# First join: the first feed-forward pairs' sums and copies and VectorE's slots moved; end: the last batch with slots and banks of its own

### Which function is being tuned?

```python
# layer 0
attn = jax.nn.softmax(scores, axis=-1)
out = out + jnp.einsum('bhij,bhjd->bhid', attn * mask, v_r)        # for each relation r
x = _ln(src + attn_out, g1, beta1)
ff = jax.nn.gelu(x @ W1 + b1, approximate=False) @ W2 + b2
x = _ln(x + ff, g2, beta2)
# layer 1
e = jnp.where(e >= 0, e, ALPHA * e)
attn = jax.nn.softmax(jnp.where(adj[:, None] > 0, e, NEG), axis=-1)
h = jnp.einsum('whqk,whkd->whqd', attn, v)
out = _layernorm(h, g1, b1)
out = jnp.concatenate([out, features], axis=-1) @ Wffn.T
out = _layernorm(out, g2, b2)
return out + features
```

### What was edited?

At the first join, ScalarE's and VectorE's 16-bit copies of the first pair's input move from its slot 1 to slot 3. GpSimd's sum of input and bias (`xb`) for the first two pairs moves to the pipeline step in which the first pair's products run: slot 4 for the first pair, slot 7 for the second. VectorE runs each of its feed-forward slots one slot later, until slot 32, where it runs two and is level again. At the end, the last batch has a table of slots of its own; its heads are turned into the first score bank, its normed rows into the second and its product goes into the projection bank, so it does not wait for the batch before it. Its residual rows get their shift added on GpSimd ahead of time, and its scaling and last sum (two passes in place of three) run on VectorE in place of GpSimd. In the batch before it the second norm is applied one slot earlier and scaled two slots earlier. The product with the features (`out_x`) of the last batch no longer waits for its normed rows, and is issued ahead of them.

```diff
--- before
+++ after
@@ -1636,12 +1636,29 @@
     STEPS_TAIL = AT["store"] // H
+    LAST = {"sums1": 38, "turn_sum": 39, "evac": 38, "turn_heads": 39, "rinv": 40, "hs": 40, "stats0": 40, "out_x": 40, "z1": 41,
+            "turn_z": 41, "hh": 42, "res": 42, "hl": 43, "out": 43, "y": 44, "stats1": 44, "z": 45, "affine": 46, "store": 48}
+
+    SECOND_LAST = {"z": 51, "affine": 51}
+
+    def is_last(b):
+
+        return number(b) == B - 1
...
+        if stage_name in LAST:
+            b = back(t, LAST[stage_name] // H)
+            if LAST[stage_name] % H == h and exists(b) and is_last(b):
+                return b
+        if stage_name in SECOND_LAST:
+            b = back(t, SECOND_LAST[stage_name] // H)
+            if SECOND_LAST[stage_name] % H == h and exists(b) and number(b) == B - 2:
+                return b
         at = AT[stage_name]
         b = back(t, at // H)
-        return b if at % H == h and exists(b) else None
+        special = (stage_name in LAST and is_last(b)) or (stage_name in SECOND_LAST and number(b) == B - 2)
+        return b if at % H == h and exists(b) and not special else None
...
@@ -1657,6 +1674,13 @@
+
+    def values_due(t, h):
+
+        half = half_due(t, h, "values")
+        if half and is_last(half[0]) and half[1] >= 2:
+            return [half, (half[0], 3)] if half[1] == 2 else []
+        return [half] if half else []
...
@@ -1743,6 +1767,18 @@
+
+        def heads_of(b):
+
+            return banks["score0"] if is_last(b) else back_bank
+
+        def turned_of(b):
+
+            return banks["score1"] if is_last(b) else back_bank
+
+        def out_of(b):
+
+            return proj if is_last(b) else back_bank
...
@@ -1800,6 +1836,8 @@
         affine = sem("affine")
+        res_raised = sem("res_raised")
+        last_affine = sem("last_affine")
...
@@ -1872,7 +1910,10 @@
                     if bo := due(t, h, "store"):
-                        sp.wait_ge(affine, count(bo, AFF, AFF))
+                        if is_last(bo):
+                            sp.wait_ge(last_affine, 2)
+                        else:
+                            sp.wait_ge(affine, count(bo, AFF, AFF))
                         sp.dma_start(rows(x_out, bo), z_out[:, bo[1] % 2]).then_inc(out_stored[bo[1] % 2], 16)
...
@@ -1925,7 +1966,7 @@
                             act.wait_ge(out_done, n)
-                        nc.scalar.activation(hh[:].rearrange("p c n -> p (c n)"), back_bank[:], ACT.Copy).then_inc(hh_ready, 1)
+                        nc.scalar.activation(hh[:].rearrange("p c n -> p (c n)"), turned_of(bf)[:], ACT.Copy).then_inc(hh_ready, 1)
                     if bg := due(t, h, "z"):
...
@@ -1998,6 +2039,10 @@
                         nc.gpsimd.tensor_tensor(half_sum[:, 2 * k:2 * k + 2], pair[:, :, 0:N], pair[:, :, N:2 * N], ALU.add).then_inc(half_done, 1)
+                    if number(t) == B - 1 + LAST["stats1"] // H and h == LAST["stats1"] % H:
+                        i = (B - 1) % 2
+                        pool.wait_ge(res_loaded[i], past["res_loaded"] + B // 2 * 16)
+                        nc.gpsimd.tensor_tensor(res[:, i], res[:, i], vrow[:, 1:2].to_broadcast([P, NT, D]), ALU.add).then_inc(res_raised, 1)
                     if bg := due(t, h, "stats0"):
...
@@ -2009,7 +2054,8 @@
                                                 ALU.subtract).then_inc(far_ready, 1)
-                    if bz := due(t, h, "affine"):
+                    bz = due(t, h, "affine")
+                    if bz and not is_last(bz):
                         i = bz[1] % 2
...
@@ -2052,7 +2098,7 @@
                         dve.wait_ge(hh_ready, count(bf, 1, 1))
-                        nc.vector.tensor_tensor(hl[:].rearrange("p c n -> p (c n)"), back_bank[:], hh[:].rearrange("p c n -> p (c n)"),
+                        nc.vector.tensor_tensor(hl[:].rearrange("p c n -> p (c n)"), turned_of(bf)[:], hh[:].rearrange("p c n -> p (c n)"),
                                                 ALU.subtract).then_inc(hl_ready, 1)
...
@@ -2064,7 +2110,7 @@
                             dve.wait_ge(z_ready, n)
-                        nc.vector.tensor_tensor(y[:, i], back_bank[:].rearrange("p (t n) -> p t n", t=NT),
+                        nc.vector.tensor_tensor(y[:, i], out_of(bg)[:].rearrange("p (t n) -> p t n", t=NT),
                                                 out_row[:].unsqueeze(1).to_broadcast([P, NT, D]), ALU.add).then_inc(y_ready, 1)
...
@@ -2129,7 +2175,7 @@
                         nc.vector.tensor_tensor(hs[:, i].rearrange("p t (h d) -> p (t h) d", h=H),
-                                                back_bank[:].rearrange("p (th d) -> p th d", d=DH),
+                                                heads_of(bv)[:].rearrange("p (th d) -> p th d", d=DH),
                                                 rinv[:].rearrange("p t c a -> p (t c a)").unsqueeze(2).to_broadcast([P, NT * H, DH]),
...
@@ -2155,6 +2201,15 @@
                         norm_stats(bg, 1, y[:, bg[1] % 2], y_ready)
+                    bz = due(t, h, "affine")
+                    if bz and is_last(bz):
+                        i = bz[1] % 2
+                        dve.wait_ge(z_ready, count(bz, 1, 1))
+                        nc.vector.tensor_tensor(z[:, i], z[:, i], vrow[:, 0:1].to_broadcast([P, NT, D]), ALU.mult).then_inc(last_affine, 1)
+                        dve.wait_ge(last_affine, 1)
+                        dve.wait_ge(res_raised, 1)
+                        dve.wait_ge(out_stored[i], past["out_stored"] + uses(back(bz, 2), 2) * 16)
+                        nc.vector.tensor_tensor(z_out[:, i], z[:, i], res[:, i], ALU.add).then_inc(last_affine, 1)
...
@@ -2240,15 +2295,17 @@
                         pe.wait_ge(heads_out, past["heads_out"] + count(bv, 1, 1))
+                        if is_last(bv):
+                            pe.wait_ge(max_done, B * H)
                         if exists(back(bv, -4)):
...
                             pe.wait_ge(max_low, past["max_low"] + count(back(bv, -2), 1, 1))
-                        elif (n := after(back(bv, 1), 1, 1)) is not None:
-                            pe.wait_ge(y_ready, n)
+                        elif not is_last(bv):
+                            pe.wait_ge(y_ready, count(back(bv, 1), 1, 1))
                         for it in range(NT):
                             for c in range(DC):
-                                last = nc.tensor.transpose(back_bank[:, it * D + c * P:it * D + (c + 1) * P],
+                                last = nc.tensor.transpose(heads_of(bv)[:, it * D + c * P:it * D + (c + 1) * P],
                                                            heads_sb[:, c, it * P:(it + 1) * P], ident[:])
...
@@ -2256,13 +2313,15 @@
                             for tt in range(NT):
-                                last = nc.tensor.transpose(back_bank[:, c * N + tt * P:c * N + (tt + 1) * P], z1[:, tt, c * P:(c + 1) * P], ident[:])
+                                last = nc.tensor.transpose(turned_of(bg)[:, c * N + tt * P:c * N + (tt + 1) * P], z1[:, tt, c * P:(c + 1) * P], ident[:])
                         last.then_inc(z_turned, 1)
                     if bf := due(t, h, "out"):
+                        if is_last(bf):
+                            pe.wait_ge(hl_ready, B)
                         for tt in range(NT):
...
                             for d in range(DC):
-                                last = three(back_bank[:, tt * D:(tt + 1) * D], hh[:, d, nodes], hl[:, d, nodes], wo[:, 0, d], wo[:, 1, d],
+                                last = three(out_of(bf)[:, tt * D:(tt + 1) * D], hh[:, d, nodes], hl[:, d, nodes], wo[:, 0, d], wo[:, 1, d],
                                              False, tt == NT - 1 and d == DC - 1)
...
@@ -2283,8 +2342,7 @@
                         last.then_inc(counted, 1)
-                    if half := half_due(t, h, "values"):
-                        bv, k = half
+                    for bv, k in values_due(t, h):
                         c, jt = k // 2, k % 2
...
@@ -2309,19 +2367,22 @@
                             last.then_inc(sums_done, 1)
-                    if bf := due(t, h, "out_x"):
-                        r = bf[1]
-                        pe.wait_ge(hl_ready, count(bf, 1, 1))
-                        for tt in range(NT):
-                            nodes = slice(tt * P, (tt + 1) * P)
-                            for d in range(DC):
-                                three(back_bank[:, tt * D:(tt + 1) * D], xh[r][:, d, nodes], xl[r][:, d, nodes], wf[:, 0, d], wf[:, 1, d],
-                                      tt == 0 and d == 0, False)
                     if bv := due(t, h, "turn_sum"):
...
                         last.then_inc(sums_turned, 1)
+                    if bf := due(t, h, "out_x"):
+                        r = bf[1]
+                        if is_last(bf):
+                            pe.wait_ge(v_ready, past["v_ready"] + B)
+                        else:
```

(35 more changed lines are left out.)

### What did one profiled run look like?

The page is one execution under the profiler, slowest core; times in us unless marked ns, Lnnn a source line. Parts: engine busy times, 40 slices in busy tenths (PEclk is TensorE's granted clock), DMA queues, the critical chain, the costliest instruction groups (busy, mean ns, idle before and its releaser), DMA issues.

```text
span 3117.4 us, 75377 instructions
## 1 busy us (share of the span) xinstructions
PE 3014.1 (97%) x27909; PEld 2052.1 (66%) x27909; DVE 2487.2 (80%) x6763; ACT 1998.1 (64%) x3703; POOL 1673.0 (54%) x1512
## 2 busy tenths in 40 slices
PE   7999999999999989999999999999999999999994
PEld 4666666666666656666666667777777777777773
DVE  5888888888888876666666668888888888888882
ACT  4666665666666555666666657777777777777773
POOL 2555555555555553434344444666666666666664
PEclk9999999999999999999999999999999999999997
DMA  5445444444444432332323234444444444444430
GB/s 165 139 137 154 131 139 132 144 134 140 138 131 141 133 113 80 68 82 75 82 68 82 68 122 131 140 144 141 139 142 143 142 141 137 137 137 137 143 124 30
DMA packets 360385, 382.56 MB, mean 123 GB/s; under 512 B 101312, under 2 KB 268864, under 8 KB 360000
## 3 DMA queue, kind: packets, MB, share of 16 engines
q1 hardware_dynamic: 358848, 376.04, 39.4%
q10 hardware_dynamic: 1152, 1.52, 0.2%
HBM read 242.16 MB, written 118.49 MB: 116 GB/s over the span
## 4 chain that ended last, share of the span: by engine, by line
PE 74%; POOL 8%; DVE 7%; issue 7%; ACT 2%; DMA 1%; SPq 0%; POOLq 0%; DVEq 0%; ACTq 0%
PE bank_down L2300 4%; PE bank_pairs L2179 4%; PE bank_score L1581 4%; PE bank_down L2583 3%; PE bank_down L2585 3%; PE bank_down L2584 3%; PE bank_pairs L2583 3%; PE bank_pairs L2584 3%; PE bank_pairs L2182 3%; PE bank_pairs L2585 3%; PE bank_score L2204 3%; PE bank_pairs L2193 3%; PE bank_proj L2164 3%; PE bank_proj L2166 3%; PE bank_proj L2165 3%
## 5 line engine op out<-in xcount | busy, mean ns | idle before, releaser
L2533 DVE TENSOR_TENSOR f_gl<-f_act,f_gh 128x512 f16<-128x512 f32 x256 | 283.5, 1108 | 227.2 <-ACT f_act L2451 226.9
L1896 ACT ACTIVATE f_gh<-bank_pairs 128x512 f32<-128x512 f32 x512 | 304.2, 594 | 242.4 <-PE bank_pairs L2182 242.2
L2108 DVE CUSTOM_DVE_ANT_0 b_junk<-bank_score,b_mask 128x256 bf16<-128x256 f32 x1024 | 390.4, 419 | 38.9 <-issue 38.2
L1414 DVE TENSOR_TENSOR a_linked<-a_prob,a_mask 128x1024 f32<-128x1024 f32 x256 | 356.8, 1394 | 3.6 <-ACT a_prob L1209 3.6
L2000 POOL TENSOR_TENSOR f_xb<-f_gh 128x512 f32<-128x512 f32 x256 | 335.8, 1312 | 32.8 <-ACT f_gh L1896 32.5
L2446 ACT ACTIVATE f_gh<-bank_pairs,s_f_b 128x512 f16<-128x512 f32 x256 | 175.4, 685 | 247.5 <-PE bank_pairs L2585 247.5
L1984 POOL TENSOR_TENSOR b_nw_root<-b_nw_var,b_minus_halves 128x2 f32<-128x2 f32 x128 | 112.6, 880 | 402.3 <-DVE b_nw_neg_mean L2049 402.3
L1209 ACT ACTIVATE a_prob<-bank_down 128x1024 f32<-128x1024 f32 x256 | 259.4, 1013 | 107.2 <-PE bank_down L1495 102.1
L1407 DVE TENSOR_REDUCE a_neg_max<-bank_pairs 128x4 f32<-128x1024 f32 x256 | 307.3, 1201 | 0.8 <-PE bank_pairs L1508 0.8
L1902 ACT ACTIVATE bank_pairs<-bank_pairs 128x512 f32<-128x512 f32 x512 | 305.5, 597 | 0.0
L2583 PE MATMUL bank_down<-s_w,f_gh 128*128 128x256 f16 x1024 | 279.1, 273 | 0.8 <-DVE f_gl L2533 0.8
(11 more groups left out here) (280 smaller groups left out, 9392.8 us busy)
## 6 DMA issues: line engine op xcount, KB each, us to landing
qk_scratch<-a_qk SPq DMA_DIRECT2D x128, 256.0 KB, 2.2
qk_scratch<-b_qk SPq DMA_DIRECT2D x128, 256.0 KB, 2.3
a_stack_a<-qk_scratch SPq DMA_DIRECT2D x192, 128.0 KB, 2.7
a_stack_b<-qk_scratch SPq DMA_DIRECT2D x192, 128.0 KB, 2.7
first_rows<-qk_scratch SPq DMA_DIRECT2D x192, 128.0 KB, 2.7
f_gl<-qk_scratch SPq DMA_DIRECT2D x192, 128.0 KB, 2.7
a_x_sb<-x_t SPq DMA_DIRECT2D x64, 256.0 KB, 2.8
a_adj_sb<-adj_t SPq DMA_DIRECT2D x64, 256.0 KB, 2.9
```

The source lines that it names most:

```text
L1414: nc.vector.tensor_tensor(linked[:, k], prob[:, k], mask[:, be[1] % 2].unsqueeze(1).to_broadcast([P, 2, NT * N]), ALU.mult).then_inc(link_ ...
L1896: nc.scalar.activation(prob[:, he], score_t[s].rearrange("p t n -> p (t n)"), ACT.Exp, scale=ALPHA).then_inc(exp_done, 1)
L2108: last = nc.vector.tensor_tensor_reduce(junk[:, s, it], score[s][:, it], mask[:, i, it], -1.0, 3e38, ALU.add, ALU.min, neg_max[:, i, col:c ...
L2533: nc.vector.tensor_tensor(gl[:, bu[1] % 2, f], act32[:, f % 2], gh[:, bu[1] % 2, f], ALU.subtract).then_inc(low_done, 1)
```

### How fast was the old version?

| | before |
|---|---|
| median of 3 | 3117.26 us (3116.36 to 3118.22) |
| profiled execution, own time | 3120.98 us |
| its span in the trace | 3117.4 us |
| TensorE (PE) busy | 3014.1 us (97%) |
| VectorE (DVE) busy | 2487.2 us (80%) |
| ScalarE (ACT) busy | 1998.1 us (64%) |
| GpSimd (POOL) busy | 1673.0 us (54%) |
| granted TensorE clock, mean | 0.99 |

### What was predicted before the run?

TensorE, busy 97% of the span, was taken as the bound, not kept busy at the first join and the last two batches' drain. Gains of 4.5 and 8.4 us made 12.9: 3104.4 us, range 3097 to 3111.

### Faster or slower?

Run time stayed within half a per cent, down by 0.42%.

| | before | after |
|---|---|---|
| median | 3116.81 us (6 runs, 3113.73 to 3119.59) | 3102.66 us (6 runs, 3098.76 to 3108.40) |
| profiled execution, own time | 3120.98 us | 3107.32 us |
| its span | 3117.4 us | 3104.7 us |

The ratio is 0.9958, 95% interval [0.9945, 0.9970]: about 13 us faster.

The account below looks back on a forecast made before the run.

Parts of the forecast that it names:

- 4.5 at the first join: First join: half of 9.3 us, made of 6.8 us TensorE waits and 2.5 us lost to the low clock.
- 8.4 at the end: Drain of the last two batches: 4.2, 2.7 and 2.5 us gained, about 1 us back.
- The wait for the masked weights: First join: TensorE waits 3.4 us because VectorE stood before a feed-forward difference without its GELU; delayed slots let masked weights ahead.
- The strongest case against the change: Join: delayed differences hold ScalarE's two GELU buffers, TensorE waits 9.3 us more, end gives 5: 3121.6 us; chance of slower 0.04.
- The wait for the low halves of the heads: First join: TensorE waits 3.4 us for GpSimd's low halves, traced to ScalarE standing before the first pair's copy.
- The half of 9.3 us at the join: First join: half counted, 4.5 us, as moved work comes back microseconds later into equally full queues.
- the 2.5 us of low clock behind the first: First join: after the first idle time the clock stood at 0.50 for 5.00 us of work, 2.5 us lost.
- The end, the heads scaled earlier: Last batch: with its own banks, heads scaled at 3076.3 in place of 3080.53, 4.2 us gained.
- The end, the product with the features out of the chain: Last batch: features product leaves the chain, half of some 5.3 us of matmuls ahead of 3092.73, 2.7 us.
- The end, VectorE's two passes: Last batch: three GpSimd passes of 1.30 us become two VectorE passes of 0.70, 2.5 us gained.
- 1 for the root behind GpSimd's other work: End: last root stands on GpSimd behind the previous batch's scaling and the raised residual, about 1 us back.

### Why the total came out as forecast, and which steps did not

The forecast was 12.9 us, 4.5 at the first join and 8.4 at the end. Measured were 13 us by the ratio, whose interval runs from 9 to 17, and, between marks in the traces, 6.2 at the join and 9.4 at the end, 15.6 together. Both parts came out larger than forecast, and several terms were off in opposite ways; that the total lies so near 12.9 is in part luck, as the whole times scatter by some us.

The cause of the join's gain is the delay of VectorE's feed-forward slots by one slot. With it alone at the join, the stretch from VectorE's first constant to the last GELU took 686.9 us, against 695.5 in the kernel that differs by the delay only, and 695.2 before. With only the copies and sums moved it took 698.1, and 689.0 with the delay on top.

The end's gain does not hang on the join: with the end changed and the delay and moves of the join taken out the kernel had a ratio of 0.9974 [0.9965, 0.9984] to the kernel before, and the stretch from the last exponential's start to the span's end took 37.7 us against 47.2. Its main causes are two, of about the same size: the last batch's heads no longer wait for the batch before (4.4 us), and its product takes less time behind its heads (4.2). No run took the slots and banks away alone, so these two sizes rest on the traces before and after.

**The wait for the masked weights: right.** The forecast was that VectorE stood before a GELU that was not there, with the masked weights behind it in its queue. The trace before, on VectorE:

```profile
1158.29 0.69 DVE L2533 TENSOR_TENSOR f_gl<-f_act,f_gh 128x512 f16<-128x512 f32 x1 [4.76 <-ACT f_act L2451]
1158.89 1.22 DVE L1414 TENSOR_TENSOR a_linked<-a_prob,a_mask 128x1024 f32<-128x1024 f32 x1
```

and after:

```profile
1156.65 1.22 DVE L1414 TENSOR_TENSOR a_linked<-a_prob,a_mask 128x1024 f32<-128x1024 f32 x1 [0.85 <-ACT a_prob L1209]
1160.29 0.69 DVE L2597 TENSOR_TENSOR f_gl<-f_act,f_gh 128x512 f16<-128x512 f32 x1 [2.42 <-ACT f_act L2512]
```

The order is turned round: the masked weights go ahead of ScalarE's table load and first GELU, and the idle time before the difference (2.42 in place of 4.76 us) holds nothing up. The strongest case against the change, that the late differences would hold ScalarE's two GELU buffers, did not come about: none of ScalarE's waits in the 60 us behind VectorE's first constant is for a difference. Only the size was counted too large: of the 3.4 us that the forecast put down to this wait, 1.2 lay ahead of the join, in both kernels.

**The wait for the low halves of the heads: wrong.** The forecast laid it on the first pair's copy, which stood on ScalarE ahead of the heads' high halves, and counted on the moved copy to shorten it. The copy did get out of the way, but the low halves came no sooner. TensorE before, at the two waits around the copy:

```profile
1142.69 0.61 PE L1495 MATMUL bank_down<-a_stack_b 98*128 98x256 f16 x4 [1.40 <-ACT a_prob L1209]
1144.96 0.39 PE L1477 MATMUL bank_back<-a_wo,a_hh 128*128 128x256 f16 x1 [1.66 <-POOL a_hl L1313]
```

and after, where one wait is left:

```profile
1147.88 0.28 PE L1477 MATMUL bank_back<-a_wo,a_hh 128*128 128x256 f16 x1 [3.40 <-POOL a_hl L1313]
```

The moved copy took away the wait of 1.4 us for ScalarE's exponentials (`a_prob`), but that time came back in the wait behind it: 1.4 and 1.7 us became 3.4, and the product began 8.2 us behind VectorE's first constant in place of 7.9. What held the low halves was GpSimd, which had still to finish the rows of the batch before (`a_z_out`). With the exponentials sooner, VectorE's next masked weights started 3.6 us behind its first constant in place of 5.6, and now ran beside GpSimd. VectorE after:

```profile
1143.36 1.25 DVE L1414 TENSOR_TENSOR a_linked<-a_prob,a_mask 128x1024 f32<-128x1024 f32 x1 [0.38 <-ACT a_prob L1209]
1144.82 1.99 DVE L2627 TENSOR_TENSOR f_x_parts<-f_x_sb,f_x_parts 128x1024 f16<-128x1024 f32 x1 [0.21 <-ACT f_x_parts L2537]
1146.74 2.17 DVE L1414 TENSOR_TENSOR a_linked<-a_prob,a_mask 128x1024 f32<-128x1024 f32 x1
```

and GpSimd at the same time:

```profile
1143.60 2.13 POOL L1350 TENSOR_TENSOR a_z_out<-a_z,a_vrow 128x512 f32<-128x512 f32 x1
1145.69 2.13 POOL L1313 TENSOR_TENSOR a_hl<-a_heads_n,a_hh 128x512 f16<-128x512 f32 x1
```

With both copies in slot 1, in the kernel that has only VectorE's delay at the join, the same two operations of GpSimd were:

```profile
1137.71 1.27 POOL L1350 TENSOR_TENSOR a_z_out<-a_z,a_vrow 128x512 f32<-128x512 f32 x1
1139.95 1.15 POOL L1313 TENSOR_TENSOR a_hl<-a_heads_n,a_hh 128x512 f16<-128x512 f32 x1 [0.97 <-ACT a_hh L1270]
```

The two engines take turns: each operation that starts while the other engine's is under way ends 1.0 to 1.1 us after that one, so 1.27 and 1.15 become 2.13 and 2.13. The Trainium skill, "SBUF — State Buffer", section "Who interferes with whom", has GpSimd share a pair of ports with VectorE under an exclusive lock, and counts a VectorE operation with two inputs in SBUF among those that contend with a GpSimd operation that reads SBUF; these rows agree.

**The half of 9.3 us at the join: the size came from two errors.** The forecast counted both waits and the 2.5 us of low clock behind the first, and took half. But 1.7 of the 6.8 us of waits lay ahead of the join, where nothing was changed, and the first wait did not shrink; on the other side, the delay alone was worth 8.6 us, more than the wait of 2.0 that it took away. With both copies two slots later and the sums moved the join was 2.1 us longer than with the delay alone: 0.6 for the copies, little more than the scatter, and 1.5 for the sums. So 4.5 lies near 6.2 by luck. Of the 1.5 us, 1.0 is a wait that only the kernels with the delay and the moved sums have: TensorE's for a difference that ran beside the moved sum of the second pair. After:

```profile
1173.79 2.88 POOL L2569 TENSOR_TENSOR f_xb<-f_x_sb,s_f_vrow 128x1024 f32<-128x1024 f32 x1
1175.43 1.78 DVE L2597 TENSOR_TENSOR f_gl<-f_act,f_gh 128x512 f16<-128x512 f32 x1 [0.98 <-ACT f_act L2512]
```

With the sums at their old place and all else as after, that difference took 0.70 us, and TensorE did not wait for it.

TensorE's busy time in the three stretches of 20 us from VectorE's first constant on, with the clock, tells where the delay's gain lies. Before:

```profile
1137.10:1157.10 20.00, 16.63 (x167) 8.69 (x167) 13.12 (x22) 11.31 (x17) 13.66 (x10) 0.83 0.55 166
1157.10:1177.10 20.00, 15.33 (x103) 6.75 (x101) 10.01 (x19) 11.15 (x19) 6.16 (x6) 0.91 0.25 66
1177.10:1197.10 20.00, 18.30 (x127) 12.34 (x128) 9.67 (x14) 11.38 (x19) 7.18 (x5) 1.00 0.45 132
```

with VectorE's delay alone:

```profile
1133.80:1153.80 20.00, 15.72 (x184) 8.36 (x186) 15.57 (x24) 13.04 (x19) 14.17 (x10) 1.00 0.54 166
1153.80:1173.80 20.00, 18.73 (x134) 9.69 (x126) 12.54 (x22) 14.73 (x26) 11.71 (x9) 1.00 0.29 76
1173.80:1193.80 20.00, 20.00 (x142) 13.70 (x141) 12.99 (x32) 10.71 (x18) 4.81 (x7) 1.00 0.44 123
```

and after:

```profile
1139.70:1159.70 20.00, 16.29 (x170) 8.66 (x170) 13.46 (x23) 11.78 (x18) 11.20 (x9) 0.91 0.47 140
1159.70:1179.70 20.00, 17.70 (x129) 8.58 (x127) 14.00 (x21) 14.03 (x24) 12.24 (x8) 1.00 0.33 91
1179.70:1199.70 20.00, 20.00 (x143) 13.82 (x142) 12.80 (x24) 11.25 (x19) 6.65 (x6) 1.00 0.46 134
```

Busy time times clock, summed over each block, is an estimate of the work done at full speed: 46.05 us before, 54.45 with the delay alone, 52.52 after. The differences, 8.4 and 6.5, are close to those measured to the last GELU (8.3 and 6.2). Most of it lies in the second and third stretch: there the wait of 2.0 us is gone, the later ones for the first attention's residual sum (1.5 us) and its spread reciprocals (1.6) shrink to nothing and 0.5, and the clock, 0.91 in the second stretch before, stays at its upper level. After, the first stretch still has 0.91, behind the 3.4 us wait.

**The end, the heads scaled earlier: right.** The forecast was 4.2 us; counted from the last exponential the scaling came 10.3 us behind it before, 5.9 after, 4.4 less. They now follow the low half of the batch before, as forecast, and no longer its second norm.

**The end, the product with the features out of the chain: right in kind, too small.** The forecast was 2.7 us, half of the matmuls' time before. The stretch from the scaled heads to the product's bias sum shrank by 4.2 us. The 24 matmuls of the kernel before ran one every 0.21 us, at the lower clock, behind a wait of 5.0 us and one of 1.4; after, the 12 that are left ran one every 0.11 us. Taking 12 away is 2.5 us of it, and the upper clock for the other 12, which the forecast left out, 1.2. With the product with the features put back behind the low half, that stretch took 11.0 us in place of 8.0, with a granted clock of 0.57 where most of the matmuls ran, and the end came only 1.5 us later, as half of it hid behind GpSimd. In two kernels with the early order the clock was low there all the same, so the order alone does not secure that 1.2.

**The end, VectorE's two passes: the size of what came back was wrong.** The forecast was 2.5 us less 1 for the root behind GpSimd's other work. From the product's bias sum to the end of the last sum the kernel took 8.3 us before, 8.3 with the scaling put back on GpSimd, and 7.4 after: 0.9. The passes gave their 2.6 (4.0 us on GpSimd, 1.4 on VectorE), but the last root started 3.9 us behind the bias sum after, against 2.2 before and with the scaling put back: GpSimd's scaling of the batch before and the raised residual (1.26 us), which stand ahead of that root, cost 1.7, not 1. With the scaling put back the bias sum came 1.25 us late at a low clock, so the scaling of the batch before, 0.4 to 0.5 of the 1.7, held nothing up there; without that, the two passes would be worth an estimated 1.3.

What stays open: why TensorE's clock was at its lower level at the last product in some executions with the new order and not in others; it moved that product by 0.7 to 1.3 us. The last 0.5 us that the moved sums cost is not accounted for. And no run has the delay with the copies as they were before, ScalarE's in slot 1 and VectorE's in slot 3, so what ScalarE's move costs or gives beside the delay is not shown.

### What carries over to other kernels?

When two pipelines share in-order queues at a join, look for the operation whose input is made on another engine in the same slot: giving that engine's new work a slot more lets the old work go ahead, and one such delay was worth 8.6 us here. Moving work from ahead of one wait gives nothing when another engine ends the next wait no sooner (1.4 and 1.7 us became 3.4), and can cost when it lands beside an engine with which it takes turns: the moved sums cost 1.5 us. Draining the last batch through its own buffers is worth as much as the wait on the batch before it (4.4 us), until another shared engine (here GpSimd, whose work for the batch before and raised residual held the last root back by 1.7 us) becomes the last to arrive.

### What did the runs show of the hardware?

GpSimd's and VectorE's operations side by side each reported up to twice their own time: 2.13 in place of 1.15 and 1.27 us on GpSimd, 2.17 in place of 1.22 on VectorE, in turns. Behind 1.4 us of idle time, at the last product with the new order, TensorE's clock stayed at its upper level (2.4 GHz) in four kernels, and was at or fell to its lower (1.2 GHz) in two, with the same matmuls before it.
